# The second latent attention's first query rotations between the weight folds; routing scores, key transposes and index tables in other units

**Trace summary.** One profiled execution on the slowest core, in us unless ns is written; L12 is line 12 of the kernel. 1 busy time (PEld: TensorE's weight loads), 2 busy tenths in 40 slices (PEclk: granted clock), 3 DMA queues, 4 the chain that ended last, 5 costly groups with the idle time before them and its releaser, 6 DMA issues.

```text
span 1421.6 us, 20724 instructions
## 1 busy us (share of the span) xinstructions
PE 1293.4 (91%) x7490; PEld 885.6 (62%) x7490; DVE 863.6 (61%) x1780; ACT 738.4 (52%) x1908; POOL 262.0 (18%) x286
## 2 busy tenths in 40 slices
PE   5988989899999999899999998997999999999863
PEld 4656656455565668577777777885566556556431
DVE  3787786566757553366546466513765766876644
ACT  3888787575667553111111122223877686786731
POOL 3333332001000001402000012201221222322122
PEclk8999997999999999999999999999999999999975
DMA  6012000200000000111113003030000000000000
GB/s 238 1 68 101 19 1 24 117 1 1 1 1 1 1 1 0 41 40 59 40 39 143 1 1 133 0 138 11 0 1 1 1 1 1 1 9 0 9 1 15
DMA packets 11906, 44.94 MB, mean 32 GB/s; under 512 B 4496, under 2 KB 7312, under 8 KB 9376
## 3 DMA queue, kind: packets, MB, share of 16 engines
q1 hardware_dynamic: 10368, 41.39, 7.8%
q0 software_dynamic: 1008, 2.17, 0.5%
q10 hardware_dynamic: 432, 0.07, 0.0%
HBM read 42.58 MB, written 1.05 MB: 31 GB/s over the span
## 4 chain that ended last, share of the span: by engine, by line
PE 71%; DVE 13%; ACT 8%; issue 6%; POOL 2%; DMA 0%; POOLq 0%; ACTq 0%; DVEq 0%
PE banks L1578 34%; PE banks L1757 8%; PE banks L1745 7%; PE banks L1736 7%; PE banks L1866 4%; ACT work L932 2%; PE banks L1630 2%; DVE x_nm L1209 2%; PE banks L1869 1%; ACT work L892 1%; DVE a_nm L1173 1%; DVE work L1405 1%; ACT work L1074 1%; POOL work L829 1%; DVE work L1193 1%
## 5 line engine op out<-in xcount | busy, mean ns | idle before, releaser
L940 ACT ACTIVATE work<-banks 128x512 f32<-128x512 f32 x256 | 140.3, 596 | 124.1 <-PE banks L1745 122.9
L932 ACT ACTIVATE work<-banks,x_nm 128x512 f32<-128x512 f32 x256 | 173.8, 691 | 38.2 <-DVE x_nm L1209 37.6
L1745 PEld LDWEIGHTS banks<-ident,work 128*128 128x128 f32 x1024 | 111.0, 142 | 116.2 <-issue 88.3
L1209 DVE TENSOR_REDUCE x_nm<-banks 128x2 f32<-128x1024 f32 x128 | 156.1, 1221 | 41.2 <-PE banks L1736 40.0
L1578 PE MATMUL banks<-XT,fold 128*128 128x256 f32 x608 | 154.2, 390 | 9.8 <-DVE work L1405 7.7
L1745 PE MATMUL banks<-ident,work 128*128 128x128 f32 x1024 | 145.6, 283 | 16.6 <-ACT work L922 9.4
L1736 PE MATMUL banks<-side,work 64*128 64x512 f32 x512 | 145.4, 643 | 1.1 <-ACT work L932 1.1
L1578 PEld LDWEIGHTS banks<-XT,fold 128*128 128x128 f32 x608 | 109.2, 193 | 37.6 <-issue 12.9
L1757 PE MATMUL banks<-work,kvr 128*64 128x256 f32 x1024 | 128.1, 393 | 1.4 <-DVE work L1516 0.7
L892 ACT ACTIVATE work<-banks,a_nm 128x256 f32<-128x256 f32 x256 | 118.3, 486 | 16.3 <-DVE a_nm L1173 13.9
L847 POOL TENSOR_TENSOR work<-work 128x512 f32<-128x512 f32 x64 | 68.1, 1064 | 268.2 <-DVE work L1405 268.2
(11 more groups left out here) (221 smaller groups left out, 2151.9 us busy)
## 6 DMA issues: line engine op xcount, KB each, us to landing
staged<-in_chunks SPq DMA_DIRECT2D x8, 2304.0 KB, 9.3
staged<-in_m_experts SPq DMA_DIRECT2D x8, 1344.0 KB, 5.8
work<-in_d_w SPq DMA_DIRECT2D x2, 1024.0 KB, 11.5
X<-in_x SPq DMA_DIRECT2D x4, 256.0 KB, 4.6
work<-in_d_win SPq DMA_DIRECT2D x1, 1024.0 KB, 8.0
out_x<-X SPq DMA_DIRECT2D x4, 256.0 KB, 2.1
work<-in_a_wq SPq DMA_DIRECT2D x1, 512.0 KB, 4.0
work<-in_a_wk SPq DMA_DIRECT2D x1, 512.0 KB, 6.4
```

Of the source, the lines that this page charges most:

```text
L932: ins = act.activation(x_P[:, i % 3, a, :], view(scores, 2, LC)[:, a, :], ACT.Exp, bias=x_nm[:, i % 4, a:a + 1], accum_out=x_rs[:, i % 4, ...
L940: free(act.activation(turned(i, a), view(e, LT, P), ACT.Copy), e)
L1209: dve.tensor_reduce(x_nm[:, i % 4, :], view(e, 2, LC), AX.X, ALU.max, negate=True)\
L1745: ins = pe.transpose(view(e, LT, P)[:, k], x_P[:, i % 3, a, k * P:(k + 1) * P], ident[:, :])
```

**Starting point.**

- device time, median of 3: 1427.51 us (1423.28 to 1427.75)
- profiled execution: time, span: 1423.67 us, 1421.6 us
- PE busy: 1293.4 us, 91% of the span
- DVE busy: 863.6 us, 61%
- ACT busy: 738.4 us, 52%
- POOL busy: 262.0 us, 18%
- PE on the chain that ended last: 71%
- 960 to 1000 us: PE busy: 30.97 of 40 us

**Task.**

```python
def _L1_xattn_ref(hidden_q, kv_c, Wq, w_kc_q, w_kc_kv, W_qr, W_kr, Wo):
    q_hk = (hidden_q @ Wq.T).reshape(Bv, Sv, H, K)
    q_big = jnp.einsum('bshk,hkq->bshq', q_hk, w_kc_q)
    sin_q, cos_q = _rope_tables(Sv, D_CQ)
    q_big = _apply_rope(q_big, sin_q[None, :, None, :], cos_q[None, :, None, :])
    sin_k, cos_k = _rope_tables(Lv, D_C)
    kv_r = _apply_rope(kv_c, sin_k[None], cos_k[None])
    q_r = jnp.einsum('bshq,hqr->bhsr', q_big, W_qr)
    k_r = jnp.einsum('bld,hdr->bhlr', kv_r, W_kr)
    scores = jnp.einsum('bhsr,bhlr->bhsl', q_r, k_r)
    attn = jax.nn.softmax(scores, axis=-1)
    ctx_c = jnp.einsum('bhsl,bld->bhsd', attn, kv_r)
    ctx_lat = jnp.einsum('bhsd,hkd->bhsk', ctx_c, w_kc_kv)
    ctx = ctx_lat.transpose(0, 2, 1, 3).reshape(Bv, Sv, H * K)
    return ctx @ Wo.T
...
x = x + _L0_attn_ref(_layernorm(x, axis=-1), ...)    # 16 heads, differential
x = x + _L0_xattn_ref(_layernorm(x, axis=-1), ...)   # latent, queries not rotated
x = x + _L0_ffn_ref(_layernorm(x, axis=-1), ...)     # top-6 routing, 8 experts, a shared one
x = x + _L1_attn_ref(_layernorm(x, axis=-1), ...)    # convolution block and MLP
x = x + _L1_xattn_ref(_layernorm(x, axis=-1), ...)
x = x + _L1_ffn_ref(_layernorm(x, axis=-1), ...)     # weights and inputs rounded to fp8
```

**Patch.** The first rotations of the second latent attention (with the transposes of its first batch's input and keys) stand among the folds instead of behind them, so that they use the ring of four slots, and the change of rings comes at the first `x_scores`. The buffers of tables, products and rotated queries lie elsewhere in `work`, and the tables of cosine and sine are loaded with the second chunk of weights, not the fourth. In the first latent attention the routing scores of a batch (`m_gate` and what follows) come one unit after the transposes. The keys of the next batch are transposed in unit 3 of 16 and not 8. The index tables of the last block are built in a step of their own, one expert step earlier.

```diff
-        add("xt", "BE"[L], 0)
-        add("kv_turn", L, 0)
-        for p in range(ahead):
-            queries(p)
+        if L == 0:
+            add("xt", "B", 0)
+            add("kv_turn", L, 0)
+            for p in range(ahead):
+                add("x_q", *divmod(p, H // 2))
...
-            if i < n and i % H == H // 2 and i // H + 1 < NB:
+            if i < n and i % H == 3 and i // H + 1 < NB:
                 add("kv_turn", L, i // H + 1)
...
-        return {2: [("xt", "C", b), ("m_gate", b)], 3: [("m_top", b, 0)], 4: [("m_top", b, 1)],
-                5: [("m_wdt", b)], 6: [("m_flat", b)], 7: [("m_soft", b)], 8: [("m_wt", b)]}
+        return {2: [("xt", "C", b)], 3: [("m_gate", b)], 4: [("m_top", b, 0)], 5: [("m_top", b, 1)],
+                6: [("m_wdt", b)], 7: [("m_flat", b)], 8: [("m_soft", b)], 9: [("m_wt", b)]}
...
     prepare[0].append(("w_start",))
+    prepare[0].append(("w_table",))
     prepare[1].append(("w_count",))
...
-            ("d_m2", 3), ("norm", "E", 3), ("scale", "E", 3),
-            ("fold", 2, 0), ("fold", 2, 1), ("fold", 2, 2), ("fold", 2, 3),
-            ("fold", 3, 0), ("fold", 3, 1), ("fold", 3, 2), ("fold", 3, 3)]
+            ("xt", "E", 0), ("kv_turn", 1, 0), ("d_m2", 3), ("r_g", 0, 0, 0), ("norm", "E", 3), ("r_g", 0, 0, 1),
+            ("scale", "E", 3), ("fold", 2, 0), ("r_g", 0, 1, 0), ("r_q", 0, 0), ("fold", 2, 1), ("r_g", 0, 1, 1),
+            ("fold", 2, 2), ("fold", 2, 3), ("r_g", 0, 2, 0), ("r_q", 0, 1), ("fold", 3, 0), ("r_g", 0, 2, 1),
+            ("fold", 3, 1), ("fold", 3, 2), ("fold", 3, 3)]
...
-            if e in (("m_sg", 0), ("xt", "E", 0)):
-                attention = e[0] == "xt"
+            if e in (("m_sg", 0), ("x_scores", 1, 0)):
+                attention = e[0] == "x_scores"
...
-        x_Q = carve(work, 15872, PAIRS, S)
+        x_Q = [carve(work, at, PAIRS, S) for at in (15872, 15552)]
+        r_cos = carve(work, 11264, 2, S)
+        r_sin = carve(work, 11776, 2, S)
         r_R = carve(work, 9728, 2, 3, S)
-        r_cos = carve(work, 11776, 2, S)
-        r_sin = carve(work, 12288, 2, S)
-        r_M = carve(work, 12800, 2, 3, S)
+        r_M = carve(work, 13184, 2, 3, S)
...
-                if c == 3:
-                    full(sp, ("d_out", NB - 1))
+                if c == 1:
+                    taken(sp, ("m_y", NE - 1, NB - 1))
                     sp.dma_start(r_cos, d["r_cos"]).then_inc(r_tables, 16)
                     sp.dma_start(r_sin, d["r_sin"]).then_inc(r_tables, 16)
...
-            def w_count(e):
+            def w_table(e):
 
                 dve.wait_ge(w_indices, 80)
                 full(dve, ("m_wt", NB - 1))
...
                 ins.then_inc(w_tables, 1)
+
+            def w_count(e):
                 full(dve, e)
```

More of the change, by code:

```diff
@@ L184, in latent @@
         nxt = "CF"[L]
[L186 to L195, removed]
-        ahead = AHEAD[L]
-        add("xt", "BE"[L], 0)
-        add("kv_turn", L, 0)
-        for p in range(ahead):
-            queries(p)
+        ahead = AHEAD[L]
+        if L == 0:
[3 more added lines that the diff above has]
+                add("x_q", *divmod(p, H // 2))
         for i in range(n + 8):
@@ L921, in x_q @@
                 full(act, e)
-                free(act.activation(x_Q[:, (H // 2 * b + g) % PAIRS, :], view(e, S), ACT.Copy), e)
+                lay = 1 if e[0] == "r_q" else 0
+                free(act.activation(x_Q[lay][:, (H // 2 * b + g) % PAIRS, :], view(e, S), ACT.Copy), e)
             def x_exp(e):
@@ L1559, in f_y @@
                                               in1=w_drow, op0=ALU.mult, op1=ALU.mult), e)
-            todo = {"w_count": w_count, "w_dmax": w_dmax, "w_quant": w_quant, "f_quant": f_quant, "f_g": f_g,
+            todo = {"w_table": w_table, "w_count": w_count, "w_dmax": w_dmax, "w_quant": w_quant, "f_quant": f_quant, "f_g": f_g,
                     "f_u": f_u, "f_scale": f_scale, "f_exponent": f_exponent, "f_round": f_round, "f_y": f_y,
@@ L1735, in x_scores @@
                     rows = slice(DC * a, DC * a + DC)
-                    ins = pe.matmul(view(e, 2, LC)[:, a], x_Q[rows, p % PAIRS, t * P:(t + 1) * P],
+                    ins = pe.matmul(view(e, 2, LC)[:, a], x_Q[lay][rows, p % PAIRS, t * P:(t + 1) * P],
                                     x_KT[rows, b % 2, :], start=True, stop=True)
```

**Estimate beforehand.** Where the change acts most, the prediction took a chain of TensorE, VectorE and GpSimd to bound the kernel. Its terms, 8 + 2 + 1.5 = 11.5 us off 1427.51, gave 1416 us, range 1410 to 1423.

**After the run.** Change in run time: -1.1%.

| | before | changed |
|---|---|---|
| device time, median of 4 | 1426.22 us (1423.28 to 1427.75) | 1409.59 us (1408.34 to 1413.99) |
| profiled execution: time, span | 1423.67 us, 1421.6 us | 1408.34 us, 1406.3 us |
| PE busy | 1293.4 us | 1282.9 us |
| DVE, ACT, POOL busy | 863.6, 738.4, 262.0 us | 863.1, 738.8, 262.5 us |

The changed kernel takes 0.9887 of the time of the kernel before, 95% interval 0.9864 to 0.991: some 16 us less. The other engines do the same work for the same time; TensorE, with the same 7490 products, is busy 10.5 us less.

A forecast was written before the change was run, and what follows sets the result against it.

The forecast's parts named there:

- The rotations: Between the weight folds and the second layer's first latent scores: 7.7 us of rotation waits and 0.6 us for input nearly vanish, 8 us.
- The index tables: At the one 3.3 us wait for index tables: built one expert step earlier, VectorE paying between two evictions, 2 us saved.
- The routing scores and the 3.8 us wait: Three of eight XT waits (1.1 us each) belong to later routing scores, 1.5 us saved; the 3.8 us wait not moved.
- The key transposes: Earlier key transposes might touch the single 3.8 us wait, taken as the start of the first latent attention: 0.
- The way to the other side: Among the folds: r_g holds shared ring banks, new waits outweigh old by 4 us, 1431 us; slower by over 0.3%: 0.04.

**Why the prediction was right, and where its terms were off.**

The main cause of the gain is the one it named. Between the weight folds and the first scores of the second latent attention, short query projections (`r_g`) stopped until VectorE had rotated the one before; laid between folds they stop no more, and the stretch shrank from 43.32 to 33.86 us, by 9.46 us. With that move alone the stretch took the same 33.86 us and the kernel 0.9924 of the time before (1415.19 against 1427.3 us), with all four moves 0.9887. The forecast was 11.5 us less, 1416 us in a range of 1410 to 1423; the medians differ by 16.6 us, the ratio gives 16.1, and the measured median of 1409.59 us lies 0.4 us under the range. That it lies no further off is in part luck: three terms were too small, and a loss that the sum had at nothing hid some 3 us of that.

- **The rotations: 8 us forecast, 9.46 measured.** The prediction added up the waits for the rotation (six, 7.7 us) and one for the input, and these are gone as it said: TensorE's idle time fell by 6.67 us in the stretch, less than the 8 since one of the six (0.44 us) lay behind the stretch, and since the first `r_q` now waits 0.96 us for GpSimd. What the sum left out is busy time, 2.79 us. Of these, 1.51 us are the clock: behind the stops before, the granted clock was 0.50 from 979 to 982 us, so TensorE ran at 1.2 GHz and not 2.4, and eight products took 3.50 us that now take 1.99. The remaining 1.3 us lie at full clock, where a group counts for longer when a stop stands behind it. A stop is dearer than its length in the table of waits. The Trainium skill, in "TensorE: Matmul & The Clock Gate", section "HAM oscillation — how this bites in real kernels", describes a kernel whose clock falls again and again while it waits for DMA between short groups of products. Here the waits were for VectorE and shorter than that kernel's, 2.19 us at most, and the trace shows one such fall, by the 3.50 us.
- **The index tables: 2 us forecast, 4.0 measured.** Built one expert step earlier, they saved the idle time that was forecast: one stop of 3.30 us became two of 0.81 and 0.55 us, 1.94 us less. The other 2 us are again the clock: behind the 3.30 us stop ten products took 4.47 us, where they now take 2.40. With the tables alone put back the stretch was 3.4 us longer; in the run with only the rotations moved the same stop stood, the granted clock stayed at 1.00, and the cost was 1.7 us, near the forecast.
- **The routing scores and the 3.8 us wait: 1.5 us forecast, 4.2 to 4.8 measured.** The prediction gave the routing scores, which now come one unit later, three of the eight waits for the transposed input, at the average of 1.1 us. The timeline of before has two of them there, 1.91 us at 426.21 and 0.78 us at 492.30; the stop of the first of the three batches is the single wait of 3.8 us on the keys' copies, which the prediction took for the start of the first latent attention. It stands at 356.65 us, in the middle: the routing scores waited for ScalarE, which did four copies of keys (1.53 us) before the copy that they needed. So it belonged to the move. With the scores alone put back, 4.8 us were lost up to the first expert product, part of it by products at half speed behind a stop of 2.42 us; with the key transposes in their old unit the later scores gained 4.2 us.
- **The key transposes: 0 forecast, a loss of about 3 us measured.** In their new unit, 3 of 16 and not 8, they stand beside the next batch's input transposes, and the shared pair of buffers makes the latter wait for ScalarE (1.43 us in one such place, 3.4 us in three). With them alone put back the kernel took 1406.52 us, 3.1 us less than with all four moves. This is what took 2.5 us of the lead away in the second latent attention: from its first scores to its last are 356.94 us with all four moves, 354.41 before and 354.30 with the rotations alone.
- **The way to the other side**, a rotation that holds the folds' buffers, did not come about: one stop of 0.96 us is all the new waiting among the folds.

In the two profiled executions the tail adds 1.9 us, in steps that no part of the change touches: before, the granted clock fell from 1352 to 1360 us (0.77 and 0.80 in the two halves), in the changed kernel it was 1.00. In all four other runs it fell somewhere between 1330 and 1360 us. So the 1.9 us are taken for chance of one execution, and the gain stands without them.

What the runs leave open is the price of a stop apart from the clock's chance: no run held the clock up through the stops before the first scores, so the split of the 9.46 us into 6.67, 1.5 and 1.3 us is read from the traces and not from an experiment.

**What to carry to other kernels.**

Short dependent products with a trip to VectorE between them cost less here when laid between long products that need nothing from it; look for a block of such products right before them. Count a stop of TensorE with the products behind it, at the time that the trace shows for them and for their like elsewhere. And ask of each moved transpose what its new neighbour in the ring of buffers waits for: a move that clears one wait may set up another, and one small move of four made the kernel slower here. Two small moves at the same place are worth timing in all four combinations, which here showed that one gained (4.2 or 4.8 us) and the other lost (1.9 or 2.5 us).

**What the runs showed of the hardware.**

Whether TensorE's clock falls behind a stop is not settled by the stop's length; as far as these runs show, it is chance. The same stop of 3.3 us for the index tables was followed by ten products that took 4.47 us in one execution (granted clock 0.50), 4.01 us in another (0.59), and 2.32 us, at full speed (1.00), in a third. Likewise a stop of 2.70 us for XT in the second latent attention: the sixteen products behind it took 1.95 us in the kernel before (granted clock 1.00), and 3.52 us with the key transposes alone put back (0.59). The timelines of before and of that run:

```profile
1181.30 0.66 PE L1745 MATMUL banks<-ident,work 128*128 128x128 f32 x4 [2.70 <-ACT XT L863]
1181.88 1.95 PE L1757 MATMUL banks<-work,kvr 128*64 128x256 f32 x16
```

```profile
1162.85 0.72 PE L1740 MATMUL banks<-ident,work 128*128 128x128 f32 x4 [2.70 <-ACT XT L855]
1163.50 3.52 PE L1752 MATMUL banks<-work,kvr 128*64 128x256 f32 x16
```

So differences of about 2 us between two traces are to be laid to a change only after the clock of the stretch has been read. The Trainium skill, in "TensorE: Matmul & The Clock Gate", section "What's actually happening", says of the clock's rise at the start of a kernel that its place varies from run to run. These executions show such a variation for its fall in the middle of one. No stop as long as these was needed for a fall either: before the first scores of the second latent attention the four stops ahead of the slow products were 0.74, 0.56, 2.19 and 1.39 us, and the granted clock was 0.50 behind them, from 979 to 982 us.
